# Rows turned in float32 and split afterwards, norm statistics first, sends in one go, and seven slot tiles per recurrence step

## The diff under test

The normalised rows are written to `row` in float32, and the transposes work on float32; the high and low parts are made when the turned rows leave PSUM, by ScalarE and VectorE. Two PSUM buffers (`turn_ps`, `state_ps`) take turns in the opening. Slot tiles are turned and split in pairs. The statistics, reciprocal roots and shifts of all four groups of tiles are computed ahead of the loop over the blocks. GpSimd sends all groups one after the other; the low part of w1 and the key decay and outer products of block 0 (`LENT`, `lent`) move to VectorE, which also has those of block 2 now. A step holds seven slot tiles in place of eight, so they take 13 steps, and the last pass begins later. `mixed` is numbered so that the four rows of a partition in a block lie together, and a block is loaded by one DMA in place of two.

```diff
-LENT = 2
-LAST_PASS_STEP = 15
+LENT = 3
+UNITS = 7
...
-    gb = mixed[0:NT * P, :].rearrange("(n s c p) d -> n c p s d", s=2, c=2, p=P)
+    gb = mixed[0:NT * P, :].rearrange("(n p j) d -> n p j d", p=P, j=TILES)
...
-        turn_ps = ps("turn_ps", (P, 1024), F16)
+        turn_ps = ps("turn_ps")
         state_ps = ps("state_ps")
         misc_ps = [ps(f"misc_ps{i}") for i in range(2)]
-        logit_ps, route_ps = (h_ps[0], y_ps[0]), h_ps[1]
+        logit_ps, route_ps, xt_ps = (h_ps[0], y_ps[0]), h_ps[1], (turn_ps, state_ps)
...
-            u = 8 * (step - FIRST_STEP) + e + ahead
-            return u if 0 <= u < SLOTS else None
+            at = 8 * (step - FIRST_STEP) + e + ahead
+            u = UNITS * (at // 8) + at % 8
+            return u if at % 8 < UNITS and 0 <= u < SLOTS else None
 
         def last_pass(step, e):
 
-            def due(b):
-                return max(8 * LAST_PASS_STEP + b // 2, 8 * (b + 3))
-            return [b for b in range(blocks) if min(due(b), 8 * STEPS - 1) == 8 * step + e]
+            first = 8 * LAST_UNIT_STEP + UNITS + 5
+            return [b for b in range(blocks) if max(first + b // 2, 8 * (b + 2) + 7) == 8 * step + e]
...
-            return 1 <= b < LENT
+            return 0 <= b < LENT
 
         ROUTE = 33
-        LAST_UNIT_STEP = FIRST_STEP + (SLOTS + 7) // 8
+        LAST_UNIT_STEP = FIRST_STEP + (SLOTS + UNITS - 1) // UNITS - 1
...
-                for c in range(2):
-                    sp.dma_start(back[b % BACK][:, 2 * c:2 * c + 2, :], gb[b, c]).then_inc(back_loaded[b % BACK], 16)
+                sp.dma_start(back[b % BACK][:, :, :], gb[b]).then_inc(back_loaded[b % BACK], 16)
...
-            pool.iota(token[:, :], [[TOK, blocks], [P, 2], [2 * P, 2]], base=0, channel_multiplier=1).then_inc(tokens_made, 1)
-            rstd_of(0)
+            pool.iota(token[:, :], [[TOK, blocks], [1, TILES]], base=0, channel_multiplier=TILES).then_inc(tokens_made, 1)
             pool.wait_ge(pad_made, 1)
             pool.iota(pad[:, :, TOKEN:TOKEN + 1].bitcast(I32).rearrange("p j a -> p (j a)"), [[P, PADS]], base=NT * P,
                       channel_multiplier=1).then_inc(pad_made, 1)
-            rstd_of(1)
-            send(0, 0, GT // 2)
-            rstd_of(2)
-            send(0, GT // 2, GT)
-            send(1, 0, GT // 2)
-            rstd_of(3)
-            send(1, GT // 2, GT)
-            for f in range(FH):
-                pool.wait_ge(w1_high, f + 1)
-                pool.tensor_tensor(w1_lo[f][:, :].rearrange("p (e n) -> p e n", n=P), w1_raw[:, :, f * P:(f + 1) * P],
-                                   w1_hi[f][:, :].rearrange("p (e n) -> p e n", n=P), ALU.subtract).then_inc(w1_split, 1)
-            send(2, 0, GT)
-            key_decay(pool, 0)
-            query_decay(pool, 0)
-            for i in range(TILES):
-                outer(pool, 0, i)
-            send(3, 0, GT)
+            for g in range(GROUPS):
+                rstd_of(g)
+            for g in range(GROUPS):
+                send(g)
...
-            def high(b):
-                wait(act, xn_done, b + 1)
-                act.activation(row[:, TILES * b:TILES * b + TILES, 0:P // 2].bitcast(F16), xn[b % 4][:, :, :],
-                               ACT.Copy).then_inc(hi_done, 1)
-
             def normal(b):
                 wait(act, shift_done, b // GB + 1)
-                wait(act, lo_done, b - 3)
                 for j in range(TILES):
-                    t = b % GB * TILES + j
-                    i = act.activation(xn[b % 4][:, j, :], xs[:, TILES * b + j, :], ACT.Identity,
-                                       bias=shift[b // GB % 2][:, t:t + 1], scale=rstd[b // GB % 2][:, t:t + 1])
+                    t = TILES * b + j
+                    i = act.activation(row[:, t, 0:P], xs[:, t, :], ACT.Identity, bias=shift[:, t:t + 1], scale=rstd[:, t:t + 1])
                 i.then_inc(xn_done, 1)
...
-                act.activation(xt[b][:, :, :].rearrange("p c t -> p (c t)"), turn_ps[:, :], ACT.Copy).then_inc(xt_done, 1)
+                act.activation(xt[b][:, 0, :], xt_ps[b % 2][:, :], ACT.Copy).then_inc(xt_high, 1)
...
             def low(b):
-                wait(dve, hi_done, b + 1)
-                dve.tensor_tensor(row[:, TILES * b:TILES * b + TILES, P // 2:P].bitcast(F16), xn[b % 4][:, :, :],
-                                  row[:, TILES * b:TILES * b + TILES, 0:P // 2].bitcast(F16), ALU.subtract).then_inc(lo_done, 1)
+                wait(dve, xt_high, b + 1)
+                dve.tensor_tensor(xt[b][:, 1, :], xt_ps[b % 2][:, :], xt[b][:, 0, :], ALU.subtract).then_inc(xt_done, 1)
+
+            def split_w1():
+                for f in range(FH):
+                    dve.wait_ge(w1_high, f + 1)
+                    dve.tensor_tensor(w1_lo[f][:, :].rearrange("p (e n) -> p e n", n=P), w1_raw[:, :, f * P:(f + 1) * P],
+                                      w1_hi[f][:, :].rearrange("p (e n) -> p e n", n=P), ALU.subtract).then_inc(w1_split, 1)
...
-            def keep_slot(u):
-                wait(dve, slot_turned, u + 1)
-                wait(dve, up_done, u - 2)
-                dve.tensor_copy(slot_t[u % 3][:, :], turn_ps[:, 0:2 * P]).then_inc(slot_t_done, 1)
+            def keep_slots(v):
+
+                n = (last_of_pair(v) - 2 * v) * P
+                wait(dve, slot_turned, v + 1)
+                wait(dve, up_done, 2 * v - 2)
+                dve.tensor_copy(slot_t[v % 2][:, 0, 0:n], turn_ps[:, 0:n]).then_inc(slot_high, 1)
+                wait(dve, slot_high, v + 1)
+                dve.tensor_tensor(slot_t[v % 2][:, 1, 0:n], turn_ps[:, 0:n], slot_t[v % 2][:, 0, 0:n],
+                                  ALU.subtract).then_inc(slot_t_done, 1)
...
-            for b in range(GB):
-                stats_of(b)
-                if b == 1:
+            for g in range(GROUPS):
+                for b in range(GB * g, GB * g + GB):
+                    stats_of(b)
+                spread(g)
+                if g >= 1:
+                    shift_of(g - 1)
+                else:
                     split_small()
-            spread(0)
-            shift_of(0)
+            shift_of(GROUPS - 1)
+            dve.wait_ge(tokens_made, 1)
+            dve.tensor_copy(row[:, :, TOKEN:TOKEN + 1].bitcast(I32).rearrange("p t a -> p (t a)"),
+                            token[:, :]).then_inc(tokens_kept, 1)
             for b in range(blocks):
                 g = b // GB
-                if b % GB == 0 and g >= 1:
-                    spread(g)
-                    shift_of(g)
                 low(b)
-                if b + GB < blocks:
-                    stats_of(b + GB)
-                if b == 3:
-                    dve.wait_ge(tokens_made, 1)
-                    dve.tensor_copy(row[:, :, TOKEN:TOKEN + 1].bitcast(I32).rearrange("p t a -> p (t a)"),
-                                    token[:, :]).then_inc(tokens_kept, 1)
                 if b == 14:
                     negative_abs(0)
 
                 if b % GB == 0 and g >= 1:
                     top_two(g - 1)
-                if b % GB == 1 and g >= 1:
                     places(g - 1)
             log_gate(0)
             top_two(GROUPS - 1)
             negative_abs(1)
             places(GROUPS - 1)
             slot_table()
+            split_w1()
...
-                    if units(k, e, 2) is not None:
-                        keep_slot(units(k, e, 2))
+                    u = units(k, e, 3)
+                    if u is not None and u % 2 == 0:
+                        keep_slots(u // 2)
...
-                wait(pe, lo_done, b + 1)
-                wait(pe, xt_done, b)
-                for c, part in enumerate((row_hi, row_lo)):
-                    for j in range(TILES):
-                        i = pe.transpose(turn_ps[:, c * TOK + j * P:c * TOK + (j + 1) * P], part(TILES * b + j), ident16[:, :])
+                wait(pe, xn_done, b + 1)
+                wait(pe, xt_done, b - 1)
+                for j in range(TILES):
+                    i = pe.transpose(xt_ps[b % 2][:, j * P:(j + 1) * P], row[:, TILES * b + j, 0:P], ident[:, :])
                 i.then_inc(xt_turned, 1)
...
-            def turn_slot(u):
-                wait(pe, slot_loaded[u % RING], 16 * (u // RING + 1))
-                wait(pe, slot_t_done, u)
-                for c in range(2):
-                    i = pe.transpose(turn_ps[:, c * P:(c + 1) * P], slot[u % RING][:, c * P // 2:(c + 1) * P // 2].bitcast(F16),
-                                     ident16[:, :])
+            def turn_slots(v):
+                wait(pe, slot_t_done, v)
+                for u in range(2 * v, last_of_pair(v)):
+                    wait(pe, slot_loaded[u % RING], 16 * (u // RING + 1))
+                    i = pe.transpose(turn_ps[:, u % 2 * P:(u % 2 + 1) * P], slot[u % RING][:, 0:P], ident[:, :])
                 i.then_inc(slot_turned, 1)
...
-                wait(pe, slot_t_done, u + 1)
+                wait(pe, slot_t_done, u // 2 + 1)
```

(68 more changed lines are left out.)

## The computation

```python
xn = layernorm(x)                                  # x: (32, 256, 128)
q, k = heads(xn @ Wq), heads(xn @ Wk * SCALE)      # 16 heads, DK = 4, DV = 8
kg, v = heads(xn @ Wg1 @ Wg2), heads(xn @ Wv)
log_gate = log_sigmoid(kg) / 16
state = state * exp(log_gate) + k v^T              # over the 256 tokens of a sequence
o = q . state
s = (silu(xn @ Wg + bg) * head_norm(o)) @ Wo
# feed-forward part
weights, idx = softmax(top_2(xn @ router_w.T))
g = sum over both experts of  weights * gelu(xn @ w1[e]) @ w2[e]
out = x + s * silu(g)
```

## Baseline

| what | value |
|---|---|
| time, median of 3 runs | 627.92 us |
| profiled execution, its own time | 631.26 us |
| profiled execution, span | 629.5 us |
| mean granted TensorE clock | 0.897 |
| TensorE (PE) busy | 422.8 us, 67% |
| VectorE (DVE) busy | 331.2 us, 53% |
| ScalarE (ACT) busy | 298.6 us, 47% |
| GpSimd (POOL) busy | 291.5 us, 46% |

### Profiler output for the unedited kernel

The page is one execution under the profiler, slowest core; times in us unless marked ns, Lnnn a source line. Parts: engine busy times, 40 slices in busy tenths (PEclk is TensorE's granted clock), DMA queues, the critical chain, the costliest instruction groups (busy, mean ns, idle before and its releaser), DMA issues.

```text
span 629.5 us, 12084 instructions
## 1 busy us (share of the span) xinstructions
PE 422.8 (67%) x3192; PEld 289.8 (46%) x3192; DVE 331.2 (53%) x802; ACT 298.6 (47%) x621; POOL 291.5 (46%) x324
## 2 busy tenths in 40 slices
PE   0311133526669898989898989889988989854242
PEld 0211112212237666666666766666666666521121
DVE  7454636455735353636453636354645454639761
ACT  0752625823344636464646464645554555640220
POOL 4116665687330444545443535352626172754521
PEclk9999999968758989999989999989898989967575
DMA  6931111023210110101111111111111111025801
GB/s 172 263 100 34 35 35 35 27 68 103 78 27 1 31 41 27 43 27 45 30 41 27 39 32 39 31 39 32 35 36 31 36 35 32 22 79 173 243 20 33
DMA packets 56255, 35.80 MB, mean 57 GB/s; under 512 B 6985, under 2 KB 53714, under 8 KB 56194
## 3 DMA queue, kind: packets, MB, share of 16 engines
q1 hardware_dynamic: 51234, 24.77, 14.5%
q0 software_dynamic: 4960, 10.27, 5.2%
HBM read 16.87 MB, written 18.14 MB: 56 GB/s over the span
## 4 chain that ended last, share of the span: by engine, by line
PE 46%; issue 20%; ACT 11%; POOL 11%; DVE 7%; SPq 1%; DMA 1%; POOLq 0%; ACTq 0%; DVEq 0%
PE y_ps L1070 14%; PE state_ps L1002 8%; POOL slots L392 6%; PE h_ps L1060 4%; ACT L506 2%; PE h_ps L1062 2%; PE h_ps L1061 2%; ACT L477 2%; PE misc_ps L1117 2%; POOL rstd L386 2%; PE turn_ps L1042 2%; ACT xn L454 2%; PE misc_ps L944 1%; PE misc_ps L1026 1%; PE misc_ps L945 1%
## 5 line engine op out<-in xcount | busy, mean ns | idle before, releaser
L420 POOL DMA_INDIRECT mixed<-silu,slot x91 | 89.3, 982 | 168.9 <-DVE silu L859 158.1
L1070 PE MATMUL y_ps<-w_sb,h_act 128*128 x728 | 110.2, 297 | 14.6 <-ACT h_act L506 14.0
L850 DVE SCALAR_TENSOR_TENSOR mix<-y_ps,slot,ya 128x128 f32<-128x128 f32 x91 | 31.9, 350 | 159.0 <-ACT ya L511 159.0
L1070 PEld LDWEIGHTS y_ps<-w_sb,h_act 128*128 128x128 f32 x728 | 93.4, 201 | 24.5 <-issue 17.6
L1060 PE MATMUL h_ps<-slot_t,w_hi 128*128 128x128 f16 x364 | 76.1, 223 | 24.3 <-issue 12.8
L1002 PE MATMUL state_ps<-kv,tri 128*128 128x512 f32 x128 | 77.9, 694 | 13.7 <-DVE qs L799 13.5
L392 POOL DMA_INDIRECT slots<-row,place_u x64 | 64.4, 1007 | 41.2 <-DVE place_u L734 22.8
L506 ACT ACTIVATE h_act<-h_ps 128x512 f32<-128x512 f32 x91 | 54.3, 597 | 56.3 <-PE h_ps L1062 55.9
L1061 PE MATMUL h_ps<-slot_t,w_hi 128*128 128x128 f16 x364 | 75.3, 221 | 0.0
L1062 PE MATMUL h_ps<-slot_t,w_lo 128*128 128x128 f16 x364 | 75.2, 220 | 0.0
L953 PE MATMUL turn_ps<-ident,row 128*128 128x128 f16 x128 | 16.3, 308 | 78.8 <-ACT xt L465 40.1
(11 more groups left out here) (213 smaller groups left out, 850.0 us busy)
## 6 DMA issues: line engine op xcount, KB each, us to landing
slot<-slots SPq DMA_DIRECT2D x91, 65.5 KB, 1.8
xs<-in_L_attn_inputs_dram SPq DMA_DIRECT2D x32, 128.0 KB, 2.7
back<-mixed SPq DMA_DIRECT2D x32, 128.0 KB, 2.5
out_dram<-xs SPq DMA_DIRECT2D x32, 128.0 KB, 2.2
slots<-pad SPq DMA_DIRECT2D x55, 65.5 KB, 2.3
mixed<-silu,slot POOLq DMA_INDIRECT x91, 2.2
w_raw<-in_L_ffn_w_dram SPq DMA_DIRECT2D x1, 1024.0 KB, 6.8
w_sb<-in_L_ffn_w_dram SPq DMA_DIRECT2D x2, 512.0 KB, 8.5
```

The lines of the kernel that those rows point to most:

```text
L420: pool.indirect_dma_start(mixed[:, :], bass.IndirectOffsetOnAxis(slot[u % RING][:, TOKEN:TOKEN + 1].bitcast(U32), 0), silu[u // 2 % (RING ...
L1070: m = pe.matmul(y_ps[u % 2][:, i * P:(i + 1) * P], h_act[u % 3][:, (2 * i + f) * P:(2 * i + f + 1) * P], w2_sb[f][:, bass.ds(experts[u][i] ...
```

## Expected

Bounds taken: GpSimd's sends and VectorE's serial routing before the first slot tile, then TensorE, then the gated sum's data movement after the last. Sum: 628 - 20 + 16 - 23 - 6 = 595 us, range 577 to 613.

## Timing with the edit

New time over old: 0.962, so faster.

The changed kernel took 605.12 us, the median of four runs (604.96 to 605.33), against 629.0 us before in the same series (625.04 to 633.1): a ratio of 0.962, 95% interval 0.957 to 0.968. It is faster by 24 us, 3.8%. The span of the profiled execution went from 629.5 to 603.0 us, 26.5 us less.

What follows compares the result with a forecast made beforehand.

Steps and rivals of the forecast that it cites:

- Opening: Before the first slot tile: with other work moved from between GpSimd's sends, the recurrence starts some 20 us earlier, gaining 20 us.
- Slot tiles: While slot tiles run: steps shorten from 31.4 to 28.8 us, but 13 replace 11.4, losing 16 us; float32 pairs even.
- End: From last send to end of span: two steps left, not three; 52 us in place of 75.5, gaining 23 us.
- The 6 us for the early steps at a low clock: Early steps running at a low clock: some 6 us more gained, added to the gain at the end.
- The rival: Slot-tile steps stay near 31.4 us through serial exponentials and decay; with half the end gains, 653 us; chance slower 0.03.

## Looking back

### Why the prediction was right in sum, and where it missed

**The main cause.** The Gelu of the first and of the last slot tile split the span in three. The change gains at both ends and loses in the middle: 19.7 us before the first Gelu, 25.7 us after the last, against 18.9 us lost between, 26.5 us of span in all (629.5 to 603.0). The gain at the end comes from seven tiles a step: with eight tiles in the changed kernel the end was again 86.3 us in place of 59.5, and the time 622.9 us in place of 605.1. The gain in the opening comes mostly from the order of the norm statistics: with the reciprocal roots back between the indirect sends on GpSimd, and the statistics inside the loop, the time was 621.6 us and 14.5 of the 19.7 us were gone. The loss between has two parts: seven tiles a step cost 6.4 us, and what else was changed cost 12.5 us (in this stretch above all the slot tiles, now turned in float32, in pairs and three places ahead), as the step of eight tiles got longer, from 32.0 to 33.1 us.

**Opening: the size was right, the cause given was too wide.** The prediction took 20 us off, for roots, the split of w1 and block 0's decays no longer standing between the sends on GpSimd. The first Gelu came 19.7 us earlier. Of the named causes only the roots showed an effect. With w1 and block 0 given back to GpSimd in the old order, nothing was lost: 604.2 us against 605.1, and the first Gelu at 161.4 us, 3.3 us earlier still. With the roots of the third and fourth group of tiles between the sends, and the statistics inside the loop, the first Gelu came at 179.2 us. What the traces show of the way: normalising on ScalarE waits for the shift, the shift for the root, the root for 8 sends of 1.0 us ahead of it on GpSimd, and those for the place numbers of an earlier group. ScalarE lost 35.0 us that way before, and 18.1 us, all at the start, after; VectorE lost 20.3 us waiting for the roots before, 2.9 us after, and 20.8 us with the roots back between the sends. The last place numbers came at 131.5 us before and at 112.1 us after. At the first key decay, where the recurrence begins, the gain was 18.0 us (138.4 to 120.3), and 16.3 of them went with the roots. The remaining 5 us of the 19.7 at the first Gelu are open: float32 rows have shorter work per block on ScalarE, but no run took them alone.

**Slot tiles: a step of the sum that failed.** The prediction took a step of eight tiles as 31.4 us and of seven as 28.8, the turning of float32 in pairs as even, and so a loss of 16 us. It was 18.9 us from the first to the last Gelu, and it came near only because two errors nearly cancel. First, the new form was not even: with eight tiles in a step the changed kernel took 33.1 us a step against 32.0, 12.5 us over all tiles. Second, seven tiles in place of eight then cost 6.4 us and not 16, as a tile less saved more than the 2.6 us taken: 33.1 - 29.5 = 3.6 us by tiles, 33.0 - 29.9 = 3.1 us by the starts of the key decay. The estimate came from two neighbouring tiles in the middle of the step, 3.2 us apart; the tile that was taken out stood at the turn of the step, where the decays and exponentials of the next block are made. That the place matters was shown by leaving place 3 empty in place of place 7: 31.5 us a step, so that this tile less saved only 1.6 us, and 630.6 us in all, the whole gain gone.

Why the eight-tile step got dearer is read from the traces, and no run took it alone. From 200 to 520 us TensorE was idle for 35.3 us before and for 49.5 us with eight tiles in the new form, some 3.5 and 5.1 us a step, while its busy time a step did not rise (28.5 and 28.0 us). Part of the idle time is the wait for the Gelu at the turn: 2.5 us a step (22.6 us in nine) where it was 1.3 (12.7 in ten). The granted clock behind the turn fell more often too, and its mean over the 320 us was 0.96 before and 0.93 with eight tiles. What the clock costs of the 12.5 us was not separated from the waits. What is excluded is VectorE's wait for a free buffer: a third buffer for the pairs took 22 us of such waits away and changed nothing (621.0 against 622.9 us). Whether the form (float32, pairs) or the distance of three places ahead makes the pause stays open.

ScalarE loads a table in front of the Gelu at the turn, in 1.28 us, and one in front of the logarithms and exponentials there, in 1.28 us too. In one turn of the changed kernel ScalarE's copy ends at 400.13 us, the load runs from 400.15 us, and the next activation begins at 401.44 us, with no gap on either side. The Trainium skill, page "ScalarE: Activation LUTs", section "What ACT_TABLE_LOAD costs", states about 1283 ns for a load, and the trace has that; it also states a drain of about 1380 ns for each switch, and the trace shows none there.

**End: the direction was right, the size was not.** Predicted were 52 us from the last send to the end, where there had been 75.5, because two steps are left in place of three and the data then set the pace: a gain of 23 us. Counted from the last Gelu the gain was 25.7 us. Counted from the last send, as the prediction did, it was 33.2: the last send went out at 560.7 us and 42.3 us followed. The middle, counted up to the last send, lost 26.4 us (369.6 to 396.0) and not 16. So the gain and the loss were each about 10 us too small, and it is luck that they cancel; the last send came 17.2 us after the last Gelu, where it had been 9.7, with the turn of a step between them. The direction holds, as the run with eight tiles shows: with three steps left the end was 86.3 us again. The pace was underrated: the prediction took 38 us for 8.4 MB, and the data moved at 259 GB/s, not 223, from 563 to 594 us.

The old numbering with two loads per block in pieces of 512 bytes took 605.5 us, against 605.1 with one load in pieces of 2 KB, so the longer pieces have no part in the gain that the times can show; the traces moved 250 and 276 GB/s from 570 to 590 us. By the Trainium skill, page "DMA: Bandwidth & Descriptors", section "Specifications", 512 bytes is the smallest transfer for the full rate; the two times agree with it, the two rates only nearly.

**The 6 us for the early steps at a low clock did not come.** From the first key decay to the first Gelu the granted clock was indeed higher, 0.84 where it was 0.72, but that stretch got only 1.6 us shorter (46.0 to 44.4), and those are in the 19.7 us already. Behind the first Gelu nothing shows the 6 us, and the clock from 200 to 520 us even fell from 0.96 to 0.93. TensorE now stands still for 4.3 us at each turn (43.0 us in ten steps), and behind all eight such pauses from 240 to 480 us the clock fell to 0.50 (stretches of 2 us), the lower of its two levels (1.2 GHz of 2.4). One turn of the changed kernel (stretch; busy PE, PEld, DVE, ACT, POOL; clock, DMA share, GB/s):

```profile
401.00:405.00 4.00, 0.40 (x6) 0.23 (x4) 1.65 (x3) 3.96 (x11) 2.23 (x3) 1.00 0.09 23
405.00:408.00 3.00, 2.47 (x10) 0.99 (x10) 1.95 (x3) 1.32 (x4) 2.81 (x3) 0.77 0.07 22
408.00:411.00 3.00, 3.00 (x24) 2.36 (x23) 1.32 (x4) 1.09 (x2) 2.80 (x4) 0.66 0.13 36
```

The pause itself was idle at full clock; an estimated 1.7 us more are lost in the 6 us that follow (3 x 0.23 + 3 x 0.34).

**The rival** said that a step would keep its 31.4 us, and 653 us would follow. Its condition did not hold: a step took 29.5 us. It was near all the same: with place 3 empty in place of place 7 a step of seven took 31.5 us, and the kernel 630.6.

In sum 595 us were predicted and 605.1 measured, inside the range of 577 to 613. Split at the two Gelus, 6 of the 10 us are the term for the low clock and 3 the middle, less 3 for the end. The other 4 lie between spans and times: the profiled span was 1.6 us above the median of the first series before (627.9), and 2.1 us below the median after.

### What to carry to other kernels

When one engine both computes small values and issues many slow transfers in order, look for the small values behind the transfers: here roots of 2.9 us, with 8 and 16 sends of 1.0 us between one and the next, delayed the first slot tile by 14.5 us, and it showed as ScalarE waiting for VectorE and VectorE for GpSimd. A loop is best judged together with what is left to do after it: seven tiles a step lost 6.4 us while they ran and won 26.8 us at the end. And when work is taken out of a periodic schedule, which place is left empty can be worth as much as the change itself (25 us here, of two places tried), so try the places before you settle on one.

### What was not expected of the hardware

The granted clock did not follow TensorE's idle time in any simple way. In stretches of 2 us from 240 to 480 us it fell to 0.50 in every step of the changed kernel, where TensorE stood still for some 4.3 us at the turn of a step, but in the kernel before in only five of eight steps (to 0.57 at the least in one of them). Two turns before had the same 1.27 and 0.69 us busy in two stretches of 2 us: the clock stayed at 1.00 behind the one at 278 us and fell to 0.50 behind the one at 342 us. What decides between them is open. From 200 to 520 us the kernel before had TensorE busy for 284.7 us at a mean of 0.96, the changed kernel 268.7 at 0.93, the one with place 3 empty 260.7 at 0.89. An elementwise power on 128 x 16 values took 2.9 us on GpSimd, four times as long as a product of 128 x 256 values there (0.72 us).
